# Four score vectors and nine blocks of weight rows, loaded one by one between weight splits, and their row sums three steps later

## The chip, the cores and the metric

The kernel runs on one core of a Trainium2 chip. The metric is device time in microseconds, as the median of the runs shown; the profiled execution has a time of its own beside it. TensorE is called PE, its weight loads PEld, VectorE DVE, ScalarE ACT, GpSimd POOL and SyncE SP. ACTq and SPq are the DMAs that ACT and SP issue; all of them share the core's DMA engines.

## What is computed

A graph of 625 nodes and 10,000 edges goes through four residual blocks: two wide graph attention layers, a relational network of three layers (three relations and a root matrix each), and a last attention block. The part that the change touches, cut to what matters:

```python
# third relational layer, 768 -> 768, three relations
xw  = einsum('nd,rde->rne', h, w_rel3)        # every relation's rows
agg = per-relation mean of xw[edge_type, src] at dst
x   = x + relu(agg + h @ w_root3 + b3)
h   = relu(layernorm(x))
# last attention block: its scores
hW  = h @ W1;  s = einsum('nhd,hd->nh', hW, a_src1);  t = same with a_dst1     # 8 heads of 96
...                                                                            # then W2, a_src2, a_dst2, 1 head of 768
```

The scores of the last block need no sum over `hW`: the kernel multiplies each row of W1 and W2 with the score vectors beforehand and appends the results to the weights as 16 and 2 more columns.

## The kernel before

All matrix products are done in split precision: a value is a high part and a low part, and each product is three matmuls (`PASSES`). A weight tile (128 rows by 384 columns in the third relational layer) goes this way: SP loads it into `stage`, a ring with room for three tiles of that width; ACT copies the high part into `pairs`, a ring of five; POOL subtracts and writes the low part (`split_lo`, L1311); only then SP may load the next tile into that place of `stage`. The ACT side is `split_hi` (L1397): the split of tile n waits until PE has used the tile that held its place in `pairs`.

The third relational layer works in two halves of 384 columns. A half c has three relation steps, called (c, 0), (c, 1) and (c, 2) here, each 90 matmuls at L945 (six weight tiles, five row tiles, three passes); then the root matrix (90 matmuls at L1193) and the aggregation over the graph (L1216, 150 matmuls), which DVE adds up to rows of x (`xo`, L2320 to L2335). After each relation step ACT copies the high part of its result from PSUM into `Hl` (L1459) and DVE writes the low part (L1756, "Hl<-ps,Hl"). PE's next step can issue only its first 12 matmuls before it needs the PSUM banks that DVE's first low part gives back. A step therefore hands over through ACT and DVE: last weight splits, high part, low part, PE.

Every engine runs its own list of instructions in order. One list of steps, `steps()`, is gone through by all engines, and at each step ACT and POOL first split as many weight tiles as `split_limit` allows. In this order stand the steps around the change:

- `graph_load`, after relation (0, 0): ACT issues the loads of the edge counts (`cg_four`, `cg_last`, 767 KB together), of a small bias, of four score vectors (each spread over 128 partitions, 384 KB) and of nine blocks of 128 rows of W1 and W2 (`held_rows`, 384 KB each: six of W1, three of W2), one behind the other.
- `graph_again`, after (0, 1), (0, 2) and (1, 0): DVE turns edge counts into `lnc` and `cw_again`, ACT takes a logarithm, POOL adds the two.
- `weigh`, by the table `WEIGH_AFTER`: DVE multiplies a held block with the score vectors and sums along the row (L2086). A block of W1 takes 16 sums of 96 columns (8 heads, 2 vectors), a block of W2 two sums of 768. Three blocks each stand after (0, 1), (0, 2), (1, 0) and (1, 1): 48, 48, 6 and 6 sums.
- `weigh_load`, after (1, 0): ACT loads the last three blocks of W2 into the places of the first three of W1.
- `weigh_split`, after (1, 1): DVE splits the 18 columns of sums; ACT and POOL append them when they split the first weight tiles of the last block.
- `combine_rows`, after (c, 2): for the first half ACT loads the bias `b3b` (spread over 125 partitions, 375 KB) and two pieces of x.

DVE and POOL can't run these sums and POOL's subtractions side by side at full pace, as the rows below show.

Of the kernel before, what the change touches and what calls it, by code (L numbers as in the profile page):

```python
# [54 lines left out]
HELD_ROWS = 9  # L55
WEIGH_AFTER = {(0, 1): ((1, 0), (1, 1), (1, 2)), (0, 2): ((1, 3), (1, 4), (1, 5)), (1, 0): ((2, 0), (2, 1), (2, 2)),
               (1, 1): ((2, 3), (2, 4), (2, 5))}
EXACT = 4096.0
# [60 lines left out]
def normalized(l, d):  # L119
    yield ("norm_T", l, d)  # L120
    yield ("norm_in", l, d)
# [270 lines left out]
def rgcn_steps():  # L392
    for i in (1, 2, 3):
        for c, (f0, w) in enumerate(RGCN_CHUNKS[i]):
            for r in range(R):
# [3 lines left out]
                if i == 3:  # L399
                    if (c, r) == (0, 0):  # L400
                        yield ("graph_load",)
                    for d in AGAIN_AFTER.get((c, r), ()):
                        yield ("graph_again", d)
                    if (c, r) == (1, 0):
                        yield ("weigh_load",)
                    for which, k in WEIGH_AFTER.get((c, r), ()):
                        yield ("weigh", which, k)
                    if (c, r) == (1, 1):
                        yield ("weigh_split",)
# [11 lines left out]
            else:  # L421
                yield ("combine_rows", c)
                for d in range(NT):
# [4 lines left out]
                    if c and d == NT - 1:  # L428
                        yield ("norm_T", 3, d - 1)
                    elif c and d:  # L430
                        yield from normalized(3, d - 1)
    first = FIRST_MATRIX[3]
    yield ("early", first)
# [67 lines left out]
def build(nc, I, out, known):  # L501
    ctx = ExitStack()
    with ctx:
        STEPS = list(steps())
        tiles_of, _ = weight_tiles(I)
        first_tile, W, begun, wend = {}, [], {}, {}
# [877 lines left out]
        def _(act):  # L1384
# [3 lines left out]
            def split_hi(upto):  # L1388
                while split[0] < min(upto, len(W)):
# [4 lines left out]
                    if n in scored_tile:  # L1394
# [3 lines left out]
                        *up("weights_hi", "weights hi", n))  # L1398
                    split[0] += 1

            def load_x(i):
# [100 lines left out]
            for s in STEPS:  # L1502
# [199 lines left out]
                elif kind == "graph_load":  # L1702
# [8 lines left out]
                    act.dma_start(b1t[:96, :8], I["b1_3"]).then_inc(*up("bias_in", "b1 in", 3, by=16))  # L1711
                    for v, name in enumerate(("a1src_3", "a1dst_3", "a2src_3", "a2dst_3")):
                        act.dma_start(score_vectors[:, v, :], I[name].partition_broadcast(128)).then_inc(
                            *up("vectors_in", "score vectors", v, by=16))
                    for k in range(6):
                        load_held(1, k)
                    for k in range(HELD_ROWS - 6):
                        load_held(2, k)
                elif kind == "graph_again":
# [678 lines left out]
```

## Time and profile before

| | us |
|---|---|
| median of 3 runs | 1698.25 (1694.74 to 1699.58) |
| the profiled execution | 1697.12 |
| its span, first to last instruction | 1695.3 |
| around the span | 1.82 |
| PE busy in the span | 1512.1 (89%) |
| DVE, ACT, POOL busy | 870.0, 599.1, 535.8 |

The times in the rows below are microseconds from the start of the span. Each row of a timeline merges instructions of one line that follow each other; in square brackets stands how long the engine was idle before the row, and what ended that.

### The profile page before, as it was taken

The page shows a single profiled execution, that of the slowest core. Times are in us where ns is not written, and L with a number is a line of the kernel's source. Part 1 is how long each engine was busy: PE and PEld are TensorE (multiplying, and loading weights), DVE is VectorE, ACT ScalarE, POOL GpSimd, SP SyncE. Part 2 cuts the span into 40 slices and gives each one's busy share as a digit, 9 for nine tenths or more (in the row PEclk, how much of TensorE's full clock was granted, in tenths as well). Part 3 has the DMA queues.
Part 4 walks back from the last instruction along what each step waited for, and adds up shares of the span by engine and source line. Part 5 has one row for each costly group of instructions (what it writes and reads, how often), then busy time and mean ns, then how long its engine had stood idle before and what let it go on. Part 6 is the DMA issues. An engine that isn't in the chain of part 4 may idle for free.

```text
span 1695.3 us, 27136 instructions
## 1 busy us (share of the span) xinstructions
PE 1512.1 (89%) x10185; PEld 1461.9 (86%) x10185; DVE 870.0 (51%) x2157; ACT 599.1 (35%) x1212; POOL 535.8 (32%) x653
## 2 busy tenths in 40 slices
PE   4978999998889999978899999999998999776797
PEld 3757988997789999978899999999997999776797
DVE  6787776316477753256623323142235743479833
ACT  3334544223344542132432232222222122268741
POOL 2235334232243331322223332323223242153322
PEclk9989999998989999987999999999998999999898
DMA  2222111122211111232111112112125232211122
GB/s 93 84 78 65 35 41 45 54 78 90 79 50 50 38 44 45 68 100 99 46 33 57 53 55 65 53 55 66 33 73 189 77 104 77 73 38 35 35 60 86
DMA packets 90859, 110.28 MB, mean 65 GB/s; under 512 B 9991, under 2 KB 80660, under 8 KB 90729
## 3 DMA queue, kind: packets, MB, share of 16 engines
q1 hardware_dynamic: 73714, 75.06, 15.3%
q10 hardware_dynamic: 17015, 33.48, 6.1%
q8 instruction: 82, 1.34, 0.3%
q14 instruction: 48, 0.39, 0.1%
HBM read 92.87 MB, written 11.78 MB: 62 GB/s over the span
## 4 chain that ended last, share of the span: by engine, by line
PE 61%; DVE 16%; issue 7%; ACT 6%; DMA 4%; POOL 4%; ACTq 1%; DVEq 1%; POOLq 0%
PE ps L945 34%; PE ps L1172 7%; PE ps L1060 6%; PE ps L1154 4%; DVE junk L2118 3%; DVE prob L2173 2%; PE ps L1216 2%; PE ps L1017 2%; DMA xl<-x_scratch 2%; PE ps L1193 2%; POOL pairs L1311 2%; PE ps L1077 1%; POOL prob L1352 1%; DMA x_first<-in_x 1%; DVE Hg L1756 1%
## 5 line engine op out<-in xcount | busy, mean ns | idle before, releaser
L1311 POOL TENSOR_TENSOR pairs<-stage,pairs 128x256 fp32r<-128x256 f32 (+2 forms) x472 | 374.4, 811 | 743.5 <-ACT pairs L1397 742.5
L945 PE MATMUL ps<-pairs,XB 128*125 128x256 f32 (+3 forms) x2760 | 390.3, 302 | 14.7 <-issue 6.2
L945 PEld LDWEIGHTS ps<-pairs,XB 128*125 128x125 f32 (+1 forms) x2760 | 379.8, 192 | 17.8 <-issue 8.0
L945 PE MATMUL ps<-pairs,XA 128*125 128x256 f32 (+4 forms) x2565 | 371.9, 306 | 15.0 <-POOL pairs L1311 4.9
L945 PEld LDWEIGHTS ps<-pairs,XA 128*125 128x125 f32 (+1 forms) x2565 | 364.8, 190 | 17.6 <-issue 7.0
L1397 ACT ACTIVATE pairs<-stage 128x256 fp32r<-128x256 f32 (+2 forms) x472 | 186.2, 420 | 497.2 <-PE ps L945 369.7
L1756 DVE TENSOR_TENSOR Hl<-ps,Hl 125x768 fp32r<-125x768 f32 (+3 forms) x57 | 43.6, 817 | 249.0 <-ACT Hl L1459 249.0
L1060 PE MATMUL ps<-AT,Hg 125*128 125x314 f32 (+1 forms) x1080 | 167.9, 316 | 3.8 <-DVE rl L2210 2.0
L1060 PEld LDWEIGHTS ps<-AT,Hg 125*128 125x128 f32 (+1 forms) x1080 | 162.7, 192 | 4.9 <-issue 2.7
L1352 POOL TENSOR_SCALAR prob<-prob,rden 125x625 f32<-125x625 f32 x80 | 82.1, 1026 | 200.3 <-DVE rden L2189 200.3
L1017 PE MATMUL ps<-ident,prob 125*125 125x125 f32 x475 | 77.6, 301 | 43.0 <-POOL prob L1352 24.2
L1172 PE MATMUL ps<-MT,Hl 125*128 125x314 f32 (+1 forms) x780 | 115.4, 308 | 0.0
L1172 PEld LDWEIGHTS ps<-MT,Hl 125*128 125x128 f32 (+1 forms) x780 | 113.8, 189 | 0.0
L1017 PEld LDWEIGHTS ps<-ident,prob 125*125 125x125 f32 x475 | 65.8, 206 | 50.8 <-issue 26.1
L2173 DVE SCALAR_TENSOR_TENSOR prob<-asb,ad 125x626 f32<-125x626 f32 x95 | 90.8, 955 | 18.1 <-ACT asb L1559 18.1
L1077 PE MATMUL ps<-Hg,AT 125*125 125x384 f32 x450 | 88.8, 358 | 2.7 <-DVE Hg L1756 2.7
L1077 PEld LDWEIGHTS ps<-Hg,AT 125*125 125x125 f32 x450 | 85.0, 200 | 3.3 <-DVE Hg L1756 2.8
L1574 ACT ACTIVATE prob<-prob,mx 125x626 f32<-125x626 f32 x95 | 77.4, 815 | 28.3 <-DVE mx L2181 19.3
L2181 DVE CUSTOM_DVE_ANT_0 prob<-prob,lnc 125x626 f32<-125x626 f32 x95 | 85.4, 899 | 1.6
L2291 DVE TENSOR_TENSOR scaled<-ps,degrees 128x628 f32<-128x628 f32 x39 | 31.6, 810 | 106.0 <-PE ps L1172 106.0
L2118 DVE CUSTOM_DVE_ANT_0 junk<-full,ab 125x256 bf16<-125x256 f32 x160 | 74.8, 527 | 0.0
L2200 DVE TENSOR_SCALAR mn<-mn 128x628 f32<-128x628 f32 (+1 forms) x40 | 21.1, 526 | 86.0 <-ACT mn L1631 86.0
(232 smaller groups left out, 1735.2 us busy)
## 6 DMA issues: line engine op xcount, KB each, us to landing
stage<-in_W SPq DMA_DIRECT2D x228, 128.0 KB, 2.3
stage<-in_rel SPq DMA_DIRECT2D x99, 192.0 KB, 2.4
stage<-in_root SPq DMA_DIRECT2D x91, 64.0 KB, 1.8
x_scratch<-xo ACTq DMA_DIRECT2D x15, 375.0 KB
xl<-x_scratch ACTq DMA_DIRECT2D x15, 375.0 KB
stage<-in_rel SPq DMA_DIRECT2D x42, 128.0 KB, 2.1
held_rows<-in_W ACTq DMA_DIRECT2D x12, 384.0 KB, 10.2
stage<-in_root SPq DMA_DIRECT2D x12, 192.0 KB, 2.4
```

The costliest lines, as they stand in the source:

```text
L945: last = mm(o, X[:rows, xi, a, P * (s0 + t):P * (s0 + t) + m], pair(n, b, w), start=k == 0 and i == 0 and t * pitch % BANK == 0, stop=k == ...
L1017: last = mm(slot(q)[:m, o:o + P], M[:, d, P * j:P * j + m], ident[:P, :P], is_transpose=True, start=j in (0, 4) or not by_pe(s), stop=True ...
L1060: last = mm(halves(q, m)[:, c, :], Hg[:, t, a, c0:c0 + m], att_of(l, h)[:P, t, b, HC * c:HC * c + HC], start=t == 0 and i == 0, stop=t == ...
L1077: last = mm(halves(q, P, 384)[:, c, :], AT[:, t, a, P * d:P * d + P], Hg[:, t, b, 384 * c:384 * c + 384], start=t == 0 and i == 0, stop=t ...
L1172: last = mm(halves(q, 128)[:, half, :], Hl[:rows, t, r, a, 128 * f:128 * f + 128], MT[:rows, r, t, HC * half:HC * half + HC], start=t == 0 ...
L1311: nc.gpsimd.tensor_tensor(pair(n, 1), staged(n), pair(n, 0).bitcast(F32), ALU.subtract).then_inc(*up("weights_lo", "weights lo", n))
L1352: nc.gpsimd.tensor_scalar(prob[:, d, :N], prob[:, d, :N], rden[:, d:d + 1], 1.0, ALU.mult, ALU.mult).then_inc(*up("prob_ready", "rows read ...
L1397: A(pair(n, 0), staged(n), ACT.Copy).then_inc(*up("weights_hi", "weights hi", n))
L1574: A(prob[:, d, :N + 1], prob[:, d, :N + 1], ACT.Exp, bias=mx[:, d:d + 1], scale=-1.0, accum_out=den[:, d:d + 1]).then_inc(*up("exp_ready", ...
L2118: V.tensor_tensor_reduce(out=junk[:, j % 2, :pw], in0=rows[:, t, c0:c0 + pw], in1=ab[:, i % 2, v, c0:c0 + pw], scale=1.0, scalar=0.0, op0= ...
L2173: V.scalar_tensor_tensor(out=prob[:, d, :N + 1], in0=asb[:, 0, :N + 1], scalar=ad8[:, heads_order[l, h] % 2, d:d + 1], in1=asb[:, 1, :N + ...
L2181: V.tensor_tensor_reduce(out=prob[:, d, :N + 1], in0=prob[:, d, :N + 1], in1=lnc[:, d, :N + 1], scale=-1.0, scalar=-FLOOR, op0=ALU.add, op ...
```

## The change

The loads of the four score vectors and of the nine blocks are taken out of `graph_load`. `split_hi` issues them instead: counted from the first weight tile of relation (0, 2), one load goes out behind each of the next 13 weight splits, first the vectors, then W1's six blocks, then W2's first three. The table `WEIGH_AFTER` moves DVE's sums: W1's blocks are summed after the aggregation of the first half (key (0, 5)) and after (1, 0), W2's after (1, 1) and (1, 2). `weigh_load` keeps its place in the steps, now behind the sums of (1, 0) in the list; `weigh_split` goes behind (1, 2).

```diff
-WEIGH_AFTER = {(0, 1): ((1, 0), (1, 1), (1, 2)), (0, 2): ((1, 3), (1, 4), (1, 5)), (1, 0): ((2, 0), (2, 1), (2, 2)),
-               (1, 1): ((2, 3), (2, 4), (2, 5))}
+WEIGH_AFTER = {(0, 5): ((1, 0), (1, 1), (1, 2)), (1, 0): ((1, 3), (1, 4), (1, 5)), (1, 1): ((2, 0), (2, 1), (2, 2)),
+               (1, 2): ((2, 3), (2, 4), (2, 5))}
...
+                    for which, k in WEIGH_AFTER.get((c, r), ()):
+                        yield ("weigh", which, k)
                     if (c, r) == (1, 0):
                         yield ("weigh_load",)
-                    for which, k in WEIGH_AFTER.get((c, r), ()):
-                        yield ("weigh", which, k)
-                    if (c, r) == (1, 1):
+                    if (c, r) == (1, 2):
                         yield ("weigh_split",)
...
+                for which, k in WEIGH_AFTER.get((c, 5), ()):
+                    yield ("weigh", which, k)
...
                     split[0] += 1
+                    beside = n - first_tile["relation", 3, 0, 2, 384]
+                    if 0 <= beside < 4:
+                        name = ("a1src_3", "a1dst_3", "a2src_3", "a2dst_3")[beside]
+                        act.dma_start(score_vectors[:, beside, :], I[name].partition_broadcast(128)).then_inc(
+                            *up("vectors_in", "score vectors", beside, by=16))
+                    elif 4 <= beside < 4 + HELD_ROWS:
+                        load_held(1 + (beside - 4) // 6, (beside - 4) % 6)
...
-                    for v, name in enumerate(("a1src_3", "a1dst_3", "a2src_3", "a2dst_3")):
-                        act.dma_start(score_vectors[:, v, :], I[name].partition_broadcast(128)).then_inc(
-                            *up("vectors_in", "score vectors", v, by=16))
-                    for k in range(6):
-                        load_held(1, k)
-                    for k in range(HELD_ROWS - 6):
-                        load_held(2, k)
```

On ACT, before, from the end of relation (0, 0) to the end of (0, 1). "pairs<-stage" is a weight split, "Hl<-ps" the high part of a step's result:

```order
L1459 ACTIVATE Hl<-ps 127x384
L1707 DMA cg_four<-edge_counts 125x4x628
L1709 DMA cg_last<-edge_counts 125x628
L1711 DMA b1t<-in_b_3 96x8
L1713 DMA score_vectors<-in_a1src 128x768
L1713 DMA score_vectors<-in_a1dst 128x768
L1713 DMA score_vectors<-in_a2src 128x768
L1713 DMA score_vectors<-in_a2dst 128x768
L1445 DMA held_rows<-in_W_3 128x768 x9
L1397 ACTIVATE pairs<-stage 128x384 x6
L1459 ACTIVATE Hl<-ps 125x2x384 x2
```

The same place on ACT after the change; the last split before "Hl<-ps" is followed by a load of its own:

```order
L1720 DMA b1t<-in_b_3 96x8
L1399 ACTIVATE pairs<-stage 128x384 x2
L1405 DMA score_vectors<-in_a1src 128x768
L1399 ACTIVATE pairs<-stage 128x384
L1405 DMA score_vectors<-in_a1dst 128x768
L1399 ACTIVATE pairs<-stage 128x384
L1405 DMA score_vectors<-in_a2src 128x768
L1399 ACTIVATE pairs<-stage 128x384
L1405 DMA score_vectors<-in_a2dst 128x768
L1399 ACTIVATE pairs<-stage 128x384
L1454 DMA held_rows<-in_W_3 128x768
L1468 ACTIVATE Hl<-ps 125x2x384 x2
```

The six splits of relation (0, 1) no longer stand behind thirteen loads: five of the thirteen stand between them, the others behind the next eight splits. On DVE, before, from the low part of relation (0, 1) into the first of its 48 sums ("weigh_junk", each with a read of its result, "summed"):

```order
L1756 TENSOR_TENSOR Hl<-ps,Hl 127x384
L1857 MEMSET asb 125x2x3
L1858 MEMSET lnc 125x5x3
L1867 TENSOR_SCALAR lnc<-cg_four 125x625
L1871 TENSOR_SCALAR cw_again<-cg_four 125x625
L1867 TENSOR_SCALAR lnc<-cg_four 125x625
L1871 TENSOR_SCALAR cw_again<-cg_four 125x625
L2086 ISA weigh_junk,summed<-held_rows,score_vectors 128x96
L2086 ISA summed 128x1
```

After the change the low part of (0, 2) follows directly, and the first sums come behind the last rows of the first half ("xo"):

```order
L1869 TENSOR_SCALAR lnc<-cg_four 125x625
L1873 TENSOR_SCALAR cw_again<-cg_four 125x625
L1758 TENSOR_TENSOR Hl<-ps,Hl 125x2x384 x2
L1758 TENSOR_TENSOR Hl<-ps,Hl 127x384
```

```order
L2322 TENSOR_TENSOR xo<-ps,b3b 125x384
L2331 SCALAR_TENSOR_TENSOR xo<-ps,inv,xo 125x384 x3
L2337 SCALAR_TENSOR_TENSOR xo<-xo,xl 125x384
L2088 ISA weigh_junk,summed<-held_rows,score_vectors 128x96
L2088 ISA summed 128x1
```

The first 48 sums have thus left the stretch between (0, 1) and (0, 2) and stand beside relation (1, 0); the second 48 went from between (0, 2) and the first half's rows to between (1, 0) and (1, 1).

## Rows read from the trace of the kernel before

**Rows 1.** The page, part 1: busy us and share, engine by engine.

```profile
PE 1512.1 (89%) x10185; PEld 1461.9 (86%) x10185; DVE 870.0 (51%) x2157; ACT 599.1 (35%) x1212; POOL 535.8 (32%) x653
```

**Rows 2.** Timeline of PE, first half: start, us, instructions, idle before and its end.

```profile
1249.64 18.14 PE L945 MATMUL ps<-pairs,XA 128*125 128x384 f32 x102
1268.11 9.77 PE L945 MATMUL ps<-pairs,XA 128*125 128x384 f32 x54 [0.32 <-DVE Hl L1756]
1281.75 8.74 PE L945 MATMUL ps<-pairs,XA 128*125 128x384 f32 x36 [3.87 <-POOL pairs L1311]
1292.55 15.50 PE L945 MATMUL ps<-pairs,XA 128*125 128x384 f32 x78 [2.05 <-DVE Hl L1756]
...
1312.73 15.55 PE L1193 MATMUL ps<-pairs,XA 128*125 128x384 f32 x78 [2.55 <-DVE Hl L1756]
...
1335.95 9.28 PE L1216 MATMUL ps<-Hl,MT 125*125 125x384 f32 x51 [2.38 <-DVE xo L2329]
```

**Rows 3.** Timeline of PE, second half, and the last block's first matmuls.

```profile
1357.19 18.16 PE L945 MATMUL ps<-pairs,XA 128*125 128x384 f32 x102
1375.58 16.14 PE L945 MATMUL ps<-pairs,XA 128*125 128x384 f32 x90 [0.23 <-DVE Hl L1756]
...
1408.45 13.95 PE L1193 MATMUL ps<-pairs,XA 128*125 128x384 f32 x78 [0.33 <-DVE Hl L1756]
...
1458.26 6.28 PE L945 MATMUL ps<-pairs,XB 128*125 128x272 f32 x48 [2.33 <-DVE xo L2320]
```

**Rows 4.** Timeline of ACT beside relation (0, 1).

```profile
1271.69 8.22 ACTq L1445 DMA_DIRECT2D held_rows<-in_W  x9
1280.01 1.35 ACT L1397 ACTIVATE pairs<-stage 128x384 fp32r<-128x384 f32 x3 [11.96 <-issue]
1288.78 1.00 ACT L1397 ACTIVATE pairs<-stage 128x384 fp32r<-128x384 f32 x2 [7.42 <-DMA stage<-in_rel]
```

**Rows 5.** Timeline of ACT beside relation (1, 1).

```profile
1377.68 1.33 ACTq L1445 DMA_DIRECT2D held_rows<-in_W  x3
...
1386.58 0.53 ACT L1397 ACTIVATE pairs<-stage 128x384 fp32r<-128x384 f32 x1 [2.16 <-DMA stage<-in_rel]
1389.14 1.07 ACT L1397 ACTIVATE pairs<-stage 128x384 fp32r<-128x384 f32 x2 [2.04 <-PE ps L945]
1390.12 1.87 ACT L1459 ACTIVATE Hl<-ps 125x768 fp32r<-125x768 f32 x3
```

**Rows 6.** Weight tiles' loads into `stage`: stretches 1266:1292, 1376:1392, 1390:1407.

```profile
DMA to landing us min/median/max: 2.7/6.6/7.8
...
DMA to landing us min/median/max: 2.3/2.4/4.1
...
DMA to landing us min/median/max: 2.2/2.3/3.2
```

**Rows 7.** DMA issues of 1328:1330: queue, count, KB each, us to landing.

```profile
b3b<-in_b ACTq DMA_DIRECT2D x1, 375.0 KB
xl<-x_scratch ACTq DMA_DIRECT2D x2, 187.5 KB
stage<-in_rel SPq DMA_DIRECT2D x1, 192.0 KB, 6.8
```

**Rows 8.** Timeline of DVE around relations (1, 0) and (1, 1).

```profile
1358.11 0.56 DVE L2335 SCALAR_TENSOR_TENSOR xo<-xo,xl 125x384 f32<-125x384 f32 x1
1374.57 2.29 DVE L1756 TENSOR_TENSOR Hl<-ps,Hl 125x768 fp32r<-125x768 f32 x3 [15.90 <-ACT Hl L1459]
...
1390.95 2.29 DVE L1756 TENSOR_TENSOR Hl<-ps,Hl 125x768 fp32r<-125x768 f32 x3 [4.26 <-ACT Hl L1459]
```

**Rows 9.** Busy us (and instructions) in three stretches: PE, PEld, DVE, ACT, POOL, clock, DMA.

```profile
1295.39:1311.73 16.34, 14.79 (x80) 14.45 (x79) 16.34 (x96) 5.71 (x11) 9.08 (x8) 0.95 0.23 63
1358.67:1374.57 15.90, 15.90 (x92) 15.88 (x91) 0.00 (x1) 3.88 (x8) 5.18 (x6) 1.00 0.23 70
1377.56:1390.95 13.39, 13.39 (x78) 13.37 (x77) 9.13 (x14) 4.51 (x9) 9.25 (x7) 1.00 0.45 148
```

## The prediction

> **What bounds the kernel now.** PE is busy 89% of the span, the next engine 51% [rows 1], so I read PE's timeline first and looked for what it waits for in the third relational layer. The two halves of that layer hold the same work, and that makes the second half a measure for the first. The first half runs from its first matmul at 1249.64 to the end of its root matrix at 1312.73 + 15.55 = 1328.28, which is 78.64 us [rows 2]; the second runs from 1357.19 to 1408.45 + 13.95 = 1422.40, which is 65.21 us [rows 3]. The 13.43 us between them are visible one by one. PE is idle 3.87 us in relation (0, 1) for a low part from POOL, 2.05 us before (0, 2) and 2.55 us before the root, both times for DVE's "Hl" [rows 2], where the second half shows 0.23 to 0.33 [rows 3]. After each of these three idles the matmuls are slower: 78 take 15.50 and 15.55 us [rows 2] against 13.95 [rows 3], so about 1.6 us each, and 36 take 8.74 where 36/78 of 13.95 is 6.44, so 2.3.
>
> Who makes PE wait? In (0, 1) it is ACT: nine block loads take its queue 8.22 us to issue, the splits behind them start 11.96 us late, and the next ones wait 7.42 us for weight tiles [rows 4], which land in 6.6 us (median) instead of 2.3 while the burst is under way [rows 6]. Before the root it is DVE: its 48 sums end at 1311.73 [rows 9], and PE gets its banks only then. The idle of 2.38 us that follows in the aggregation is another matter: there DVE waits for `b3b` [rows 2, 7]. That load stays where it is, so I leave this wait in.
>
> **What the change takes away.** The burst behind (0, 0) and the sums in the first half both go. If nothing took their place, the first half would run like the second: minus 13.4 us. That is term A.
>
> **Term B, the hand-over of (0, 1).** The last weight split ahead of a step's high part gates it, since ACT works in order: two splits at 1389.14, the high part at 1390.12 in the second half [rows 5]. The second of them needs its tile at 1389.14 + 0.53 = 1389.67. SP could ask for that tile only when POOL had emptied its place: the first split of the pair before ended at 1386.58 - 2.16 = 1384.42 [rows 5], POOL's part takes 9.08 / 8 = 1.1 us [rows 9], so 1385.5. The tile thus has 4.15 us to land. In relation (0, 1) two vector loads will be in flight just then. Three rows bound the landing: 2.3 us with no other load [rows 6], 4.1 us, the worst beside three held blocks [rows 5, 6], and 6.8 us beside `b3b` and two pieces of x [rows 7]. The last is nearest: one of its loads is spread over partitions as the vectors are, and 375 + 2 x 187.5 = 750 KB is nearly the 768 KB of two vectors. With 6.8 the high part is 2.65 us late, and PE's idle of about 2.9 us brings slower matmuls, 1.6 us as above: B = 4.25 us. With 4.1 it is 0; with the burst's worst, 7.8 [rows 6], it is 3.65 + 1.6 = 5.25. For (0, 2) the loads in flight are held blocks, where 4.1 is the nearest row and leaves nothing late.
>
> The Trainium skill speaks for the cheap end here: its page "DMA: Bandwidth & Descriptors", section "Queues, rings and completion order", says that each DMA engine takes turns between the queues that have work, packet by packet, so that SP's tile would share with one ACT queue however much stands in it. By that rule B would be 0 and the time that of the first rival below. The 4.1 us agree with it, the 6.8 and 6.6 us don't [rows 6, 7].
>
> **Term C, issuing on ACT.** Each of the 13 loads now stands behind a split. One issue took 1.33 / 3 = 0.44 us and began while ACT was still computing [rows 5]; a split takes 0.53. So most of it is covered by the split ahead. Where no one waits it costs nothing; in the two gating pairs, of (0, 1) and (0, 2), two issues stand ahead of the high part. Ends: 0 and 4 x 0.44 = 1.8 us. I take 0.2 per hand-over, 0.4 in all, as the covered case is what the row shows.
>
> **Term D, the second 48 sums.** They now stand between DVE's low parts of (1, 0) and (1, 1). The stretch of the first 48 sums shows their price: 16.34 us, in which POOL was busy 9.08 us with 8 instructions [rows 9]. About one sum passes per POOL instruction, so the other 40 take the remaining 7.26 us, 0.18 each. The new place starts at 1377.56 and has 7 POOL instructions before 1390.95 [rows 9], though stretched there by longer sums: 7 x 1.13 + 41 x 0.18 = 15.3, so the end is 1392.9, 1.9 us after the low part of (1, 1) was begun [rows 8]. If the last pair of POOL's falls behind the sums, it is 5 x 1.13 + 43 x 0.18 = 13.4, and nothing is late. I take 1.5 us. Queued behind the sums are that low part and, behind it, PE. Whether the idle of about 1.8 us slows the matmuls too is open: after 2.05 and 2.55 us it did, after 2.38 it did not (51 in 9.28 is 0.182 each, 13.95 / 78 is 0.179) [rows 2, 3]. Ends: 0 and 1.9 + 1.6 = 3.5.
>
> **What I cost at nothing, and its cover.** The first 48 sums start behind the first half's last rows, at 1358.11 + 0.56 = 1358.67, and DVE has nothing else until 1374.57, when it waits for ACT [rows 8]. POOL's first four of the six subtractions there fall into them [rows 9]: 4 x 1.13 + 44 x 0.18 = 12.4, end 1371.1, 3.5 us to spare; at the full 16.34 they would be 0.4 us late. The last six sums and the split of the 18 columns follow (1, 2). DVE's low part there ends about 1410; six such sums, with POOL beside them, fill at most the 9.13 us of the third stretch [rows 9], so until 1419 or 1420. ACT and POOL may wait for them a little, but PE first uses those tiles at 1458.26 [rows 3]. The reload of three blocks on ACT waits for sums that are done by 1371. Late splits of single tiles are covered as well: one began 2.16 us late and PE's next idle was 0.23 [rows 3, 5], since `pairs` holds five tiles.
>
> **The sum.** -13.4 + 4.25 + 0.4 + 1.5 = -7.25 us. The profiled execution took 1697.12 us; that gives 1689.9. It lies 1.1 us below the median of 1698.25, to which my number refers: 1691.0.
>
> **Rivals.** (1) The spaced loads disturb nothing: a weight tile lands within 4.1 us even beside vectors. Then B is 0 and -13.4 + 0.4 + 1.5 = -11.5, 1686.8; with C and D at zero too it is 1684.8. For it speaks the row with three blocks in flight, against it the row with `b3b`. (2) All three hand-overs come at their upper ends: -13.4 + 5.25 + 1.8 + 3.5 + 0.4 = -2.4, 1695.8. For it speaks that PE loses 1.6 us at nearly every longer idle. (3) Slower than before: the loads stretch over more than two steps, and `stage`, with three places, becomes the bound. A place is busy for landing + 0.53 + 1.13 us, and PE goes through six tiles in 16.14 us, 2.69 each [rows 3]. So it decides from a landing of 3 x 2.69 - 1.66 = 6.4 us if every tile sees it. At 7.8 us [rows 6] a tile takes 3.15 us, 0.46 too much, for 14 tiles 6.5 us; seven pairs with a slow start of 1.6 us add 11.2. With C and D that is -13.4 + 6.5 + 11.2 + 0.4 + 1.5 = +6.2, 1704.5. Against it: 2.3 to 2.4 us is what half the tiles beside the three held blocks saw [rows 6], and nine of the 13 loads are such blocks. (4) The change frees ACT, but PE ends the half at the same time, because something else there (the edge counts for DVE, `b3b`) does not come earlier: 1698. Against it: both are issued relative to ACT's own steps and move with them.
>
> **Chances.** Forecast 0.42, rival 1 0.27, rival 2 0.20, rival 3 0.06, rival 4 0.05. A difference of 0.3%, 5.1 us, is about what a measurement of this kernel can tell from no change, so faster means below 1693.2. The forecast lies there but for 0.03, rival 1 wholly, rival 2 with 0.04: 0.39 + 0.27 + 0.04 = 0.70 faster. Within 0.3% lie 0.03 + 0.16 + 0.05 = 0.24, and slower is rival 3, 0.06. The range runs from rival 1's best, 1684.8, less about 1 for the scatter of runs, to rival 2's 1695.8 and as much above: 1684 to 1697. It leaves out rival 3, and of the others what scatters beyond.
>
> **What would show it.** A: ACT's splits in (0, 1) come in pairs 5.3 us apart and PE's 3.87 us idle is gone; the root follows (0, 2) after 0.3 us. B: ACT waits for a DMA of `stage` ahead of the high part of (0, 1), and PE's idle behind it is near 2.9 us; if it is 0.3, rival 1 holds. D: DVE's low part of (1, 1) starts about 1.5 us after ACT's high part is there. Wrong I would be altogether if the tiles of (0, 2) and of the root land in more than 6.4 us throughout.

## The result, and the profile after

The changed kernel takes 1688.69 us (median of 7 runs, 1685.78 to 1691.77) where the kernel before takes 1697.13 us beside it (7 runs): a ratio of 0.9949 [0.9934, 0.9963], 8.44 us less. The prediction had 7.25 us less. The two agree better than the terms behind them do: two were right (A and C), one loss that was priced in did not come (B), and two losses came that were priced too low (D) or not at all (the aggregation).

The profiled execution took 1685.78 us with a span of 1684.0 us. The two halves of the third layer and the stretch between them tell where the time went. First the busy times by stretch, here the first and the second half of the kernel after (PE, PEld, DVE, ACT, POOL, granted clock, DMA share, GB/s):

```profile
1247.86:1313.35 65.49, 64.38 (x363) 63.40 (x362) 14.45 (x27) 21.92 (x38) 27.99 (x26) 1.00 0.50 157
1343.53:1411.85 68.32, 65.96 (x362) 64.96 (x362) 49.02 (x232) 17.42 (x36) 23.72 (x24) 0.98 0.28 84
```

and the same two halves before:

```profile
1249.64:1328.28 78.64, 69.84 (x363) 68.57 (x362) 43.29 (x198) 21.95 (x38) 27.94 (x26) 0.91 0.42 131
1357.19:1422.40 65.21, 64.42 (x362) 63.41 (x362) 25.80 (x40) 17.41 (x36) 25.59 (x24) 1.00 0.28 87
```

DVE's load has moved from the first half (43.29 to 14.45 us) into the second (25.80 to 49.02). The first half is 13.15 us shorter and PE runs there at full clock (1.00 for 0.91); the second is 3.11 us longer. The aggregation between them went from 28.91 us (1328.28 to 1357.19) to 30.18 (1313.35 to 1343.53), 1.27 us longer. Together -13.15 + 3.11 + 1.27 = -8.77 us. PE's timeline of the kernel after has each of them in a row, against [rows 2, 3]:

```profile
1247.86 18.14 PE L947 MATMUL ps<-pairs,XA 128*125 128x384 f32 x102
1266.32 16.12 PE L947 MATMUL ps<-pairs,XA 128*125 128x384 f32 x90 [0.33 <-DVE Hl L1758]
1282.77 13.99 PE L947 MATMUL ps<-pairs,XA 128*125 128x384 f32 x78 [0.33 <-DVE Hl L1758]
...
1299.35 14.00 PE L1195 MATMUL ps<-pairs,XA 128*125 128x384 f32 x78 [0.46 <-DVE Hl L1758]
1313.18 5.44 PE L1218 MATMUL ps<-Hl,MT 125*125 125x384 f32 x30
1320.75 22.94 PE L1218 MATMUL ps<-Hl,MT 125*125 125x384 f32 x120 [2.12 <-DVE xo L2331]
1343.53 18.16 PE L947 MATMUL ps<-pairs,XA 128*125 128x384 f32 x102
...
1379.89 15.55 PE L947 MATMUL ps<-pairs,XA 128*125 128x384 f32 x78 [1.80 <-DVE Hl L1758]
```

The idles of 3.87, 2.05 and 2.55 us in the first half are gone, and so are the slow matmuls behind them (15.50 and 15.55 us for 78, now 13.99 and 14.00). The price stands in two rows: 1.80 us idle before (1, 2) and 15.55 us behind it, and 22.94 us for the 120 matmuls behind the wait for `b3b`. That wait was there before too (2.38 us), without slow matmuls after it. The granted clock in two stretches right behind the two idles, against 1.00 in the stretch ahead of each:

```profile
1322.00:1324.00 2.00, 2.00 (x9) 2.00 (x8) 1.22 (x4) 0.00 (x0) 0.00 (x0) 0.59 0.21 77
1380.00:1382.00 2.00, 2.00 (x8) 2.00 (x9) 2.00 (x5) 0.00 (x0) 0.00 (x0) 0.59 0.01 2
```

TensorE's clock has two levels, 2.4 GHz (1.00) and 1.2 GHz (0.50); a mean of 0.59 is mostly the lower. ACT beside (0, 1), where term B was expected, waits for weight tiles (1.00 and 2.39 us), but not at the hand-over:

```profile
1270.81 0.53 ACT L1399 ACTIVATE pairs<-stage 128x384 fp32r<-128x384 f32 x1 [1.00 <-DMA stage<-in_rel]
1270.82 0.40 ACTq L1405 DMA_DIRECT2D score_vectors<-in_a1src  x1
...
1277.53 0.53 ACT L1399 ACTIVATE pairs<-stage 128x384 fp32r<-128x384 f32 x1 [2.39 <-DMA stage<-in_rel]
1277.54 0.34 ACTq L1405 DMA_DIRECT2D score_vectors<-in_a2src  x1
1279.87 0.52 ACT L1399 ACTIVATE pairs<-stage 128x384 fp32r<-128x384 f32 x1 [1.81 <-PE ps L947]
1279.89 0.34 ACTq L1405 DMA_DIRECT2D score_vectors<-in_a2dst  x1
1280.41 0.53 ACT L1399 ACTIVATE pairs<-stage 128x384 fp32r<-128x384 f32 x1
1280.43 0.34 ACTq L1454 DMA_DIRECT2D held_rows<-in_W  x1
1280.84 1.87 ACT L1468 ACTIVATE Hl<-ps 125x768 fp32r<-125x768 f32 x3
```

The last two splits follow each other without a wait and the high part comes directly behind; each issue runs beside the split ahead of it. What remains on DVE ahead of (1, 1)'s low part are the second 48 sums, which began at 1363.90 and end only here, 1.6 us after ACT's first high part is there (1376.48 + 0.8):

```profile
1378.71 0.25 DVE L2088 CUSTOM_DVE_ANT_0 weigh_junk<-held_rows,score_vectors 128x96 bf16<-128x96 f32 x1
1378.88 0.08 DVE L2088 DVE_READ_ACCUMULATOR2_ANT summed<- 128x1 f32 x1
1378.88 2.27 DVE L1758 TENSOR_TENSOR Hl<-ps,Hl 125x768 fp32r<-125x768 f32 x3
```

### The profile page after: what moved, and what is told of

The parts are those of the page before. It is cut to its first block, busy times and chain, and to the rows that moved or that the text cites. A ratio compares the mean times of both kernels' runs of the same rounds, so it can differ in the third digit from the quotient of the medians.

```text
span 1684.0 us, 27136 instructions
## 1 busy us (share of the span) xinstructions
PE 1510.2 (90%) x10185; PEld 1461.1 (87%) x10185; DVE 860.7 (51%) x2157; ACT 599.6 (36%) x1212; POOL 534.7 (32%) x653
## 3 DMA queue, kind: packets, MB, share of 16 engines
q1 hardware_dynamic: 73714, 75.06, 15.3%
## 4 chain that ended last, share of the span: by engine, by line
PE 63%; DVE 15%; issue 7%; ACT 6%; DMA 4%; POOL 3%; DVEq 1%; ACTq 0%; POOLq 0%
PE ps L947 35%; PE ps L1174 7%; PE ps L1062 6%; PE ps L1156 4%; DVE junk L2120 3%; DVE prob L2175 2%; PE ps L1218 2%; PE ps L1019 2%; DMA xl<-x_scratch 2%; PE ps L1195 2%; POOL pairs L1313 1%; PE ps L1079 1%; POOL prob L1354 1%; DVE Hg L1758 1%; DMA x_first<-in_x 1%
## 5 line engine op out<-in xcount | busy, mean ns | idle before, releaser
L947 PE MATMUL ps<-pairs,XA 128*125 128x256 f32 (+4 forms) x2565 | 367.9, 304 | 10.9 <-DVE asp L2120 3.0
L2202 DVE TENSOR_SCALAR mn<-mn 128x628 f32<-128x628 f32 (+1 forms) x40 | 21.4, 534 | 84.7 <-ACT mn L1640 84.7
```

Source lines behind the costliest of these rows:

```text
L947: last = mm(o, X[:rows, xi, a, P * (s0 + t):P * (s0 + t) + m], pair(n, b, w), start=k == 0 and i == 0 and t * pitch % BANK == 0, stop=k == ...
```

## The experiments

Each kernel is compared by two numbers. "Layer" is the time from the first matmul of (0, 0) to the end of the second root in the profiled execution: 172.76 us before, 163.99 after. The median holds the rest of the kernel too, and that scatters: span less layer is between 1519 and 1528 us in the profiled executions of before, after and the first ten experiments. So the layer tells the mechanism, and the median whether it counts. The layer is one execution per kernel: an idle near 2 us may or may not bring some 1.5 us of slow matmuls with it (last section), so less than that between two layers proves little. Each ratio is to the kernel before as it ran beside that experiment.

| kernel | layer, us | median, us (runs) | ratio to before |
|---|---|---|---|
| before | 172.76 | 1697.13 (7) | |
| after | 163.99 | 1688.69 (7) | 0.9949 [0.9934, 0.9963] |
| loads only | 172.61 | 1700.08 (12) | 1.001 [0.9995, 1.0024] |
| sums only | 170.01 | 1697.72 (12) | 0.9982 [0.9968, 0.9995] |
| sums one step earlier | 162.55 | 1685.23 (6) | 0.9916 [0.9895, 0.9937] |
| two loads per split | 167.57 | 1687.44 (6) | 0.9934 [0.9913, 0.9955] |
| sums earlier, bias earlier | 158.46 | 1683.85 (6) | 0.9917 [0.9894, 0.9939] |
| bias earlier alone | 160.90 | 1687.97 (6) | 0.9932 [0.9909, 0.9954] |
| vectors last | 162.96 | 1689.51 (8) | 0.9952 [0.9931, 0.9972] |
| four blocks and two | 160.97 | 1684.55 (6) | 0.9917 [0.9895, 0.9939] |
| counts alone beside (0, 1) | 167.76 | 1692.41 (1) | |
| four and two, bias earlier | 158.01 | 1683.71 (6) | 0.9917 [0.9895, 0.994] |
| parts of 112 partitions | 160.98 | 1684.45 (4) | 0.9914 [0.9885, 0.9943] |
| parts of 112 everywhere | 157.15 | 1668.95 (4) | 0.9839 [0.9818, 0.986] |

### Each half of the change alone

Loads only: the spaced loads, with the old table of sums.

```diff
-WEIGH_AFTER = {(0, 5): ((1, 0), (1, 1), (1, 2)), (1, 0): ((1, 3), (1, 4), (1, 5)), (1, 1): ((2, 0), (2, 1), (2, 2)),
-               (1, 2): ((2, 3), (2, 4), (2, 5))}
+WEIGH_AFTER = {(0, 1): ((1, 0), (1, 1), (1, 2)), (0, 2): ((1, 3), (1, 4), (1, 5)), (1, 0): ((2, 0), (2, 1), (2, 2)),
+               (1, 1): ((2, 3), (2, 4), (2, 5))}
```

> The loads are spaced as in the changed kernel, the sums stand where they stood before. My theory (the sums had to move because spaced loads end late): in the changed kernel W1's last block is issued at 1296.3 and lands some 3.4 us later, so DVE, sitting in front of its first sum after relation (0, 1), waits until about 1300, sums for 16.3 us and gives PE the low part of (0, 2) near 1316 instead of 1298.3, 18 us late with slower matmuls behind it (1.6); the 3.1 us that the sums of (1, 0) cost in the changed kernel go. About 1688.7 + 18 + 1.6 - 3.1 = 1705. Rival (the spacing of the loads is the whole gain, the place of the sums does not matter): 1686 to 1689.

Layer 172.61, no gain at all. The waits beside (0, 1) are gone, but the sums now wait for W1's blocks, the last of which ACT issues at 1299.70. PE's timeline, then DVE's:

```profile
1286.14 13.98 PE L947 MATMUL ps<-pairs,XA 128*125 128x384 f32 x78 [1.28 <-DVE Hl L1758]
...
1312.48 16.41 PE L1195 MATMUL ps<-pairs,XA 128*125 128x384 f32 x78 [10.23 <-DVE Hl L1758]
```

```profile
1302.71 0.26 DVE L2088 CUSTOM_DVE_ANT_0 weigh_junk<-held_rows,score_vectors 128x96 bf16<-128x96 f32 x1 [13.63 <-DMA held_rows<-in_W]
...
1311.48 2.28 DVE L1758 TENSOR_TENSOR Hl<-ps,Hl 125x768 fp32r<-125x768 f32 x3
```

One idle of 10.23 us takes the place of three. It came out shorter than expected because POOL, out of tiles by then, is quiet: 48 sums take 8.8 us, where they took 16.34 beside POOL [rows 9].

Sums only: the new table, with the old burst of loads in `graph_load`.

```diff
-                    beside = n - first_tile["relation", 3, 0, 2, 384]
-                    if 0 <= beside < 4:
...
+                    for v, name in enumerate(("a1src_3", "a1dst_3", "a2src_3", "a2dst_3")):
...
+                    for k in range(6):
+                        load_held(1, k)
+                    for k in range(HELD_ROWS - 6):
+                        load_held(2, k)
```

> The loads go out in one burst as before, the sums stand where the change puts them. My theory: ACT again spends 8 us issuing and PE idles about 3.9 us in relation (0, 1) with slower matmuls behind it, high part to high part 24.4 us instead of 16.4, so 8.1 us of the gain go: 1688.7 + 8.1 = 1696.8, as the kernel before or a little under. Rival (the gain comes from taking DVE's sums out of the first half): about 1689.

Layer 170.01. The waits of the burst are all there, that of the root is gone, and that of (1, 2) is new:

```profile
1286.13 8.14 PE L947 MATMUL ps<-pairs,XA 128*125 128x384 f32 x36 [3.90 <-POOL pairs L1313]
1296.92 15.48 PE L947 MATMUL ps<-pairs,XA 128*125 128x384 f32 x78 [2.65 <-DVE Hl L1758]
...
1314.77 13.99 PE L1195 MATMUL ps<-pairs,XA 128*125 128x384 f32 x78 [0.23 <-DVE Hl L1758]
...
1393.60 14.02 PE L947 MATMUL ps<-pairs,XA 128*125 128x384 f32 x78 [1.83 <-DVE Hl L1758]
```

So the two edits are worth -0.15 and -2.75 us alone and -8.77 together: spaced loads come too late for the old place of the sums, and only the later sums let them. That settles term A as the sum of two causes which have to go together.

### Term D: where the sums stand

Sums one step earlier: the first 48 after (0, 2), the second 48 after the aggregation, where nothing waits for DVE; `weigh_split` goes back behind (1, 1).

```diff
+WEIGH_AFTER = {(0, 2): ((1, 0), (1, 1), (1, 2)), (0, 5): ((1, 3), (1, 4), (1, 5)), (1, 0): ((2, 0), (2, 1), (2, 2)),
+               (1, 1): ((2, 3), (2, 4), (2, 5))}
```

> The loads are spaced as in the changed kernel; the first 48 sums stand after (0, 2), where DVE idles 17.3 us in the changed kernel until the bias has landed, the second 48 after the first half, the others after (1, 0) and (1, 1). My theory: PE's idle of 1.80 us before (1, 2) and the 1.6 us of slower matmuls behind it are the price of 48 sums between (1, 0) and (1, 1); they go, 1688.7 - 3.1 = 1685.6, and DVE's first sum after (0, 2) waits little, since W1's last block is there by about 1300. Rival (the sums beside the root hold up POOL or the first half's rows as much as they held up PE before): 1688.7 or more.

Four blocks and two: the table of the changed kernel, but four blocks' sums after the aggregation and two after (1, 0).

```diff
-WEIGH_AFTER = {(0, 5): ((1, 0), (1, 1), (1, 2)), (1, 0): ((1, 3), (1, 4), (1, 5)), (1, 1): ((2, 0), (2, 1), (2, 2)),
+WEIGH_AFTER = {(0, 5): ((1, 0), (1, 1), (1, 2), (1, 3)), (1, 0): ((1, 4), (1, 5)), (1, 1): ((2, 0), (2, 1), (2, 2)),
```

> The changed kernel with four blocks of W1 summed after the first half and two after (1, 0), 64 and 32 sums instead of 48 and 48. My theory: the first group has 3.8 us to spare and the fourth block takes 16 x 0.18 = 2.9, the second group ends some 5 us earlier and no longer holds up the low part of (1, 1): PE's 1.80 us idle and 1.6 us of slower matmuls go, 1688.7 - 3.1 = 1685.6. Rival (the longer first group delays the low part of (1, 0) by a POOL instruction or two, 1 to 2 us, and the gain is eaten): 1688.

Both take the idle before (1, 2) away, and the slow matmuls behind it. With the sums one step earlier the layer is only 1.44 us shorter all the same, as PE idles 1.28 and 1.00 us before (0, 2) and the root there (0.33 and 0.46 in the changed kernel). Sums earlier, then four and two:

```profile
1382.57 14.04 PE L947 MATMUL ps<-pairs,XA 128*125 128x384 f32 x78 [0.23 <-DVE Hl L1758]
```

```profile
1381.15 14.03 PE L947 MATMUL ps<-pairs,XA 128*125 128x384 f32 x78 [0.23 <-DVE Hl L1758]
```

Four and two shortens the layer by 3.02 us, what the second half had lost (3.11). Term D is thus shown as a place in DVE's order, and 3 us is its size in the changed kernel, half of it slow matmuls.

### The wait for the bias

Bias earlier alone: `b3b` and the first piece of x are loaded behind the 14th split instead of at `combine_rows`.

```diff
+                    elif beside == 4 + HELD_ROWS:
+                        act.wait_ge(*at("stage lo", 2, 1, 2))
+                        act.dma_start(b3b[:, :], I["b3_3"].partition_broadcast(P)).then_inc(
+                            *up("bias2_in", "b3 in", by=16))
+                        load_x(xr["row_part", 0, 0])
```

> The changed kernel, with the bias and the first piece of x loaded behind the 14th split. DVE is free beside the root here, so nothing but the load is moved. My theory: the 2.12 us idle in the first half's aggregation goes, and the slower matmuls behind it (120 in 22.94 us where 120 of the other half's pace take 21.4) too: 1688.7 - 3.2 = 1685.5. Rival (DVE waits for the second piece of x right after, and PE with it): 1688.7 less 0.5 at most.

Sums earlier, bias earlier: the same edit on top of the earlier sums.

> The sums as in the kernel with early sums (first 48 after (0, 2)), and the bias of the third layer with the first piece of x loaded behind the 14th split instead of after the last split of the root. My theory: PE's idle of 2.1 to 2.4 us in the first half's aggregation is the wait for the bias, which lands 6 us after its issue; issued some 5 us earlier it is there when PE's first 30 matmuls of the aggregation end, but DVE's 48 sums beside the root end only near 1319 to 1322, so a part of the idle stays: 1685.2 - 2.0 = 1683. Rival (the wait is for the sums or for x, not for the bias): 1685.2, unchanged.

Bias alone: the 150 matmuls of the aggregation run in one row, without idle or slow stretch, and the layer is 3.09 us shorter.

```profile
1320.00 26.58 PE L1218 MATMUL ps<-Hl,MT 125*125 125x384 f32 x150
```

Its median moved by 0.7 us only, less than the 3 us that were expected and within what the rest of the kernel scatters; with the earlier sums the layer is 158.46 and the median 1683.85. In the first half of bias alone the largest idle left is 0.86 us, before the root (0.46 in the changed kernel). Four and two with the bias earlier puts the two edits shown above together:

> Two edits together: the row sums of four blocks of W1 stand after the first half and those of two after (1, 0), and the bias and the first piece of x are loaded behind the 14th split. Each alone gave: layer 160.97 and 160.90 us, against 163.99 in the changed kernel. Theory (they act on different waits, of (1, 1) to (1, 2) and of the aggregation, and add up): the layer is 163.99 - 3.02 - 3.09 = 157.9 us, and the time 1688.7 - 6.1 = 1682.6 us, below the 1683.85 of the early sums with the early bias. Rival (the medians move less than the layer does, as the early bias alone moved it by 0.7 of 3.1 us): about 1684, not to be told from either edit alone.

The layer is 158.01 us where 157.9 was expected, so the two add up; the median, 1683.71, is 5 us below the changed kernel's, but not to be told from four and two alone (1684.55).

### Term B: what delays a weight tile

Two loads per split: the 13 loads go out two at a time, behind seven splits.

```diff
+                    for load in (2 * beside, 2 * beside + 1):
+                        if 0 <= load < 4:
...
+                        elif 4 <= load < 4 + HELD_ROWS:
```

> As the changed kernel, but two loads behind each of 7 splits instead of one behind each of 13. The prediction's term for a late weight tile, tested: with twice the bytes in flight beside relation (0, 1) the tile that gates its high part lands in 6.6 to 7.8 us instead of 3.1, comes 2.5 to 3.7 us late, and slower matmuls follow: 1688.7 + 4 to 5 = 1693. Rival (a weight tile only shares with what the other queue moves at that moment, so more behind it changes little): 1688.7.

Now the hand-over of (0, 1) does what term B describes: the gating split's tile takes 5.5 us to land (6.6 to 7.8 were expected), the split waits 1.44 us for it, and PE idles 2.21 us with slow matmuls behind. ACT, then PE:

```profile
1286.23 0.53 ACT L1399 ACTIVATE pairs<-stage 128x384 fp32r<-128x384 f32 x1 [1.44 <-DMA stage<-in_rel]
```

```profile
1289.05 15.53 PE L947 MATMUL ps<-pairs,XA 128*125 128x384 f32 x78 [2.21 <-DVE Hl L1759]
```

The median is inconclusive: four of its six runs lie at 1687.2 to 1687.5, two at 1694.0 and 1695.8, and the profiled execution, with the layer of 167.57, is the one at 1694.0.

Vectors last: the nine blocks go first and the spread vectors last, beside the root.

```diff
-                    if 0 <= beside < 4:
+                    if HELD_ROWS <= beside < HELD_ROWS + 4:
...
+                    elif 0 <= beside < HELD_ROWS:
+                        load_held(1 + beside // 6, beside % 6)
```

> The changed kernel with the order of the 13 loads turned: nine blocks first, the four vectors, each spread over 128 partitions, last. The prediction priced a weight tile's landing by the row beside a load that is spread over partitions (6.8 us) against 4.1 beside plain blocks. If spreading is what delays, weight tiles beside relation (0, 1) land within 4.1 us here and within 4.5 to 6.6 beside the vectors, now near the root; if it is the edge counts' load from before that delays, they land in 5 to 6.6 us here too. The time is 1688.7 in both cases, as none of these tiles gates.

The four weight tiles asked for first beside (0, 1), from 1270.0 to 1277.4, still land in 5.0 to 6.2 us, although no vector is in flight (5.3 to 6.6 in the changed kernel, from 1265.1 to 1272.5); those of 1301:1315, beside the vectors or just behind them, land in 2.5 (median, at most 4.2). So the spread vectors don't explain the late tiles of (0, 1). What else is in flight there are the edge counts.

Counts alone: all 13 loads begin six splits later, so that only the edge counts are left beside (0, 1).

```diff
-                    beside = n - first_tile["relation", 3, 0, 2, 384]
+                    beside = n - first_tile["relation", 3, 0, 2, 384] - 6
```

> The 13 spaced loads begin six weight splits later, behind the splits of the root's tiles instead of those of (0, 2)'s, so that beside relation (0, 1) only the edge counts are in flight. Theory (the edge counts alone slow the weight tiles there): the tiles asked for while those 767 KB arrive land in 5 to 6 us, as in the changed kernel, in which vectors follow, and the tiles beside the vectors, now a relation later, land in about 2.5 us. Rival (the vectors and blocks are what slows them, as term B had it): the tiles beside (0, 1) land in 2.3 to 2.6 us and those beside the vectors in 4 us or more. The layer, from the first matmul of (0, 0) to the end of the second root: 163 us by the theory, as in the changed kernel, since B was near 0 there; the same by the rival; so the landings decide.

The counts alone do it. Landings of the weight tiles asked for in 1267:1276, beside the counts, and in 1289:1302, beside vectors:

```profile
DMA to landing us min/median/max: 5.2/6.6/6.8
...
DMA to landing us min/median/max: 2.3/4.1/4.8
```

Vectors slow a tile as well, to 4.1 us and at most 4.8, which the theory had at 2.5; but the worst comes from the counts. The layer was expected to be the same and is 3.8 us longer: held blocks were now in flight ahead of `b3b`, and PE's idle there grew to 4.18 us. Why the counts are so much worse per KB shows in a stretch where only they (0.14 MB) and SP's weight tiles (0.10 MB) move, 1272:1274:

```profile
1272.00:1274.00 2.00, 2.00 (x13) 2.00 (x12) 0.00 (x0) 0.53 (x1) 1.02 (x1) 1.00 0.33 120
```

Only 0.33 of the 16 engines are busy, some five, and 120 GB/s move, though two queues have work: an estimate from this row is that the counts run on those five, for long, and that the tile waits for its share on them. The counts lie on 125 partitions, as `b3b` and x do, the vectors and blocks on 128. The Trainium skill, page "DMA: Bandwidth & Descriptors", section "Why a DMA increments its semaphore by 16 and not by 1", says that a load from SP or ACT uses the largest number of engines, up to 16, that divides the slowest dimension of its access patterns: 16 for 128 partitions, and by the same rule 5 for 125. The 0.33 agrees with it.

Parts of 112 partitions: the changed kernel, with each of those loads (of x, the first half's pieces) cut into 112 and 13 partitions, the same bytes.

```diff
+                    for q0, q1 in ((0, 112), (112, P)):
+                        act.dma_start(cg_four[q0:q1, :, :],
+                                      cn_scr[:P * (NT - 1), :].rearrange("(t p) n -> p t n", p=P)[q0:q1]).then_inc(
+                            *up("graph_in", "four in", by=16))
...
+                        for q0, q1 in ((0, 112), (112, P)):
+                            act.dma_start(b3b[q0:q1, :], I["b3_3"].partition_broadcast(q1 - q0)).then_inc(
+                                *up("bias2_in", "b3 in", by=16))
```

> The changed kernel, with the edge counts, the bias b3b and the first half's pieces of x each loaded in two pieces, 112 partitions and 13, instead of one of 125. Theory (a load over 125 partitions runs on five of the 16 DMA engines and fills those for long: while the edge counts arrive the trace shows a third of the engines busy and 120 GB/s for several us, and a weight tile waits for its share on just those): the counts pass in 2 to 4 us, the first four weight tiles beside relation (0, 1) land in 3 to 4 us instead of 5.3 to 6.6, the splits of (0, 1) wait at most 0.5 us for DMA; b3b is there 2 us earlier, PE's idle in the aggregation goes from 2.12 to 0.5 us or less, and the 120 matmuls behind it take 21.4 us. Layer 164.0 - 1.6 - 1.6 = 160.8 us, time about 1685.5 us. The Trainium skill, page DMA: Bandwidth & Descriptors, section Why a DMA increments its semaphore by 16 and not by 1, says that the number of engines divides the count of partitions, which makes it 5 for 125 and 16 for 112. Rival (it is the bytes in flight that slow a tile, however they are spread): landings stay at 5 to 6 us beside (0, 1), the aggregation's idle stays near 2 us, and the time is 1688 to 1690 us.

The small bias `b1t`, queued right behind the counts, is the measure of how long they take. Its row in the DMA issues of the changed kernel, and of this one:

```profile
b1t<-in_b ACTq DMA_DIRECT2D x1, 3.0 KB, 10.8
```

```profile
b1t<-in_b ACTq DMA_DIRECT2D x1, 3.0 KB, 4.7
```

While the counts come in, all engines are busy:

```profile
1272.00:1274.00 2.00, 2.00 (x11) 2.00 (x12) 1.18 (x2) 0.00 (x0) 0.00 (x0) 1.00 1.09 295
```

The weight tiles of (0, 1) land in 3.4 us (median, 1272:1288) where the changed kernel has 4.8 (1266:1282). The first two, asked for while the counts come in, still take 4.8 and 5.0 us, longer than the expected 3 to 4, so bytes count too; but no split of (0, 1) waits for them, and every pair goes out as a pair:

```profile
1275.24 1.10 ACT L1399 ACTIVATE pairs<-stage 128x384 fp32r<-128x384 f32 x2 [3.30 <-PE ps L947]
...
1286.08 0.53 ACT L1399 ACTIVATE pairs<-stage 128x384 fp32r<-128x384 f32 x1
```

`b3b` is used 3.68 us after its issue (1319.70 to 1323.38) instead of 6.02 (1313.47 to 1319.49), and the aggregation's idle is gone from PE's timeline with no load moved:

```profile
1319.42 26.62 PE L1218 MATMUL ps<-Hl,MT 125*125 125x384 f32 x150
```

The layer is 160.98 us, 160.8 were expected, but the parts differ: the aggregation alone gave 3.88 us (30.18 to 26.30), and longer idles before the two roots (1.04 and 0.60 us for 0.46 and 0.32) took most of 0.87 back. The weight tile beside `b3b` lands in 4.5 us; the prediction's row for it was 6.8 [rows 7], in the changed kernel 7.0. The rival, bytes alone, falls. A cut into two pieces that 16 does not divide was not run. Against the mere cutting as the cause speaks that in 1272:1274 the queue of the counts alone takes 78.5% of the 16 engines' time here and 19.4% in counts alone, four times as much and not twice.

Parts of 112 everywhere: four and two, bias earlier, and the two pieces for the counts, `b3b` and every load and store of x in the kernel.

```diff
+                for q0, q1 in ((0, 112), (112, P)):
+                    act.dma_start(xl[q0:q1, i % 2, c0:c0 + w], src[P * d + q0:P * d + q1, c0:c0 + w]).then_inc(
+                        *up(f"x_in{i % 2}", "x in", i, by=16))
...
+                for q0, q1 in ((0, 112), (112, P)):
+                    act.dma_start(dst[q0:q1], ap[q0:q1]).then_inc(*up(f"x_out{i % 2}", "x stored", i, by=16))
```

> Four and two blocks, the early bias, and the 112 + 13 pieces for the edge counts, b3b and every load and store of x in the kernel. Theory: in the third layer little is left to gain (158.0 us with the first two edits; the idle of 0.96 us before (0, 2) goes to 0.33, so about 157); elsewhere x is loaded and stored 55 times over 125 partitions, and POOL's wait for x (43 us over 8 times in the changed kernel) shrinks, but only where PE waits behind it does that count, so 1674 to 1682 us. Rival (x is never what PE waits for, and each extra piece costs ACT 0.34 us): 1683 to 1688 us.

1668.95 us: 29 us less than the 1698.10 of before beside it, 20 less than the changed kernel and some 15 less than four and two with the bias earlier (1683.71), which is what the pieces add; and below the expected range, whose price for x was too cautious. The layer gives 157.15 us, as expected; the rest of the kernel is 1509.4 us (1666.5 - 157.15), 10 below the lowest of the others. DMA's share of the chain of work that ended last goes from 4% with four and two, bias earlier, to 1%. The chain's row of each, in that order:

```profile
PE 63%; DVE 15%; issue 7%; ACT 6%; DMA 4%; POOL 3%; DVEq 1%; ACTq 0%; POOLq 0%
```

```profile
PE 68%; DVE 14%; issue 6%; ACT 6%; POOL 2%; DMA 1%; DVEq 1%; ACTq 0%; POOLq 0%
```

POOL's waits for loads of x (`x_scratch`, then `in_x`) go from 46.5 and 21.6 us to 33.1 and 12.0. Whether loads or stores give more of the gain was not tried apart.

## Why the prediction was right or wrong

**Term A, -13.4 us: right.** The second half was the measure of what the first could be, and the first is now 65.49 us, 13.15 less. ACT's splits in (0, 1) don't come in clean pairs, as the prediction's sign for it had it (two wait 1.00 and 2.39 us for tiles), but the five places of `pairs` cover that, as was said. That both edits are needed for it was not in the prediction; loads only and sums only show it.

**Term B, +4.25 us: wrong, about 0.** The step that failed is the choice of the nearest row: the landing of 6.8 us beside `b3b`, taken because one of its loads is "spread over partitions as the vectors are". The spreading was not what made that row slow; 125 partitions were, and the vectors lie on 128. The time budget of 4.15 us was sound: in loads only the gating tile takes 5.1 us to land, 0.95 too many, and its split waits 0.98. There the second of the two vectors in flight (`a2src`) was issued 0.2 us ahead of the tile (1278.53 and 1278.7). In the changed kernel the tile lands in 3.1: an earlier tile that came late had held back that vector to 1277.54, 1.2 us behind the gating tile's own issue at 1276.3. So that B came at nothing here, and not at the 1 us of loads only, is partly luck. Across the experiments that space the loads one by one the gating tile costs 0 to 1 us of PE's idle (0.32 to 1.28), with 78 matmuls in 13.97 to 14.01 us behind it, so the 1.6 us for slow ones don't come at such an idle. Rival 1, whose mechanism is B = 0, was the better description. The rule that spoke for it, in the Trainium skill, page "DMA: Bandwidth & Descriptors", section "Queues, rings and completion order", is that an engine takes turns between the queues that have work. By it a second load in ACT's queue costs a tile nothing; here the tile took 5.1 us with the second vector ahead of it and 3.1 with that vector behind, so the cost is small, but the runs don't show it as none.

**Term C, +0.4 us: about 0.** The issues in the two gating pairs took 0.34 to 0.51 us each and ran beside the split ahead: the low end of its range.

**Term D, +1.5 us: mechanism right, size off, 3.1 us.** The 48 sums took 14.98 us (1363.90 to 1378.88) where 15.3 was worked out, and the idle grew by 1.57 us (0.23 to 1.80) where 1.5 was taken. What is missing is the slow matmuls behind that idle, 1.5 us (15.55 for 14.04), which the prediction left open and kept in the upper end (3.5) alone. In sums only and vectors last the same idle came without them, so which of the two sizes D takes was not to be told beforehand from these rows.

**What was costed at nothing.** The first 48 sums took 1344.92 to 1357.05, 12.1 us (12.4 worked out), and made nothing late; the tail of sums wasn't late either. The wait for `b3b` was left in, rightly (2.38 before, 2.12 after), but as unchanged: behind it 120 matmuls now take 22.94 us instead of some 21.4, which is the 1.27 us by which the aggregation grew. A wait that costs only its idle in one trace was taken as a constant, and it isn't one.

By the layer -7.25 became -8.77 (by the medians -8.44). A, B and C together, the first half, came at -13.15 where -8.75 was forecast, 4.4 us off on one side, nearly all of it B; D and the aggregation were off by 1.6 and 1.3 on the other. That these nearly cancel is luck: the time lies in the range, but not by the case that was forecast.

## What to carry to other kernels

When a price is taken from "the nearest row", ask what makes that row slow before judging nearness by size or by shape: here two loads alike in KB and in being spread differ by the number of DMA engines they run on, and the DMA share of a stretch (0.33 at 120 GB/s) tells it. Look for loads on a number of partitions that 16 does not divide (125 here, the only one tried) that move beside the tiles PE waits for, and cut them into a piece of a multiple of 16 and a rest: the same bytes, and some 15 us less in this kernel. And when work goes from one half of a symmetric layer into the other, price the engine's order in its new place with the slow matmuls that a new idle may bring, not the idle alone.

## What the runs showed of the hardware that was not expected

An idle of about 2 us sometimes slows the next matmuls and sometimes doesn't, at the same place in the program. Before (1, 2), 78 matmuls took 15.53 to 15.57 us after idles of 1.80 to 1.88 us in five kernels (the changed one, two loads per split, bias alone, counts alone, parts of 112), but 14.02 after 1.83 and 1.87 us in sums only and vectors last. In the aggregation 120 took 22.9 us after 1.87 to 2.43 us in five kernels, and 21.4 after 1.95, 2.22 and 2.38 in sums only, loads only and the kernel before. The granted clock goes with it: 0.59 and 0.55 behind the idle before (1, 2) in the changed kernel (1380:1382, 1382:1384), 1.00 in sums only (1393:1395, 1395:1397) and vectors last (1385:1387, 1387:1389). Behind idles of up to 1.28 us they were never slow. What decides between the two stays open. A price for an idle near 2 us should keep both ends, with and without 1.5 us.

DVE's sums run at quite different paces by what POOL does. Loads only, with POOL quiet, has all 48 alike; the changed kernel's second 48, beside POOL, do not (duration ns min/median/max). In that order:

```profile
L2088 DVE CUSTOM_DVE_ANT_0 weigh_junk<-held_rows,score_vectors x48: 251/252/259, 1302.7 to 1311.3; 128x96 bf16<-128x96 f32 x48
```

```profile
L2088 DVE CUSTOM_DVE_ANT_0 weigh_junk<-held_rows,score_vectors x48: 246/251/1581, 1363.9 to 1378.7; 128x96 bf16<-128x96 f32 x48
```

The median is the same and the longest six times as long: seven of the 48 take 1.05 to 1.58 us, the others 0.25, and POOL starts seven instructions of 1.0 to 1.6 us in that stretch. So a sum either runs free or waits for one whole POOL instruction. An estimate from the stretches with none, four, seven and eight POOL instructions (8.8, 12.1, 14.98 and 16.34 us): 48 sums take some 8.8 us, and 0.8 to 1.0 us more for each POOL instruction. That number decides what a place for the sums costs.
